# A later begin for the split of each expert's weights

**Profiler page.** One profiled execution on the slowest core, in us unless ns is written; L12 is line 12 of the kernel. 1 busy time (PEld: TensorE's weight loads), 2 busy tenths in 40 slices (PEclk: granted clock), 3 DMA queues, 4 the chain that ended last, 5 costly groups with the idle time before them and its releaser, 6 DMA issues.

```text
span 623.2 us, 14114 instructions
## 1 busy us (share of the span) xinstructions
PE 530.5 (85%) x3389; PEld 455.9 (73%) x3390; DVE 339.9 (55%) x814; ACT 262.4 (42%) x523; POOL 259.2 (42%) x450
## 2 busy tenths in 40 slices
PE   2589997898887840599999999699999999999993
PEld 1467786777776620488888888588888888888883
DVE  1447876776677448456534436644744643347431
ACT  1145564555554332446423325623633633236230
POOL 5221355345445462633534443254345254442222
PEclk9659999879889755699999999899999999999998
DMA  8630101001001016621111156326016111260000
GB/s 219 160 151 2 35 19 35 17 18 34 17 18 35 18 40 156 232 82 36 53 39 47 42 178 192 113 88 206 25 52 228 32 52 37 69 216 27 20 20 27
DMA packets 25604, 48.05 MB, mean 77 GB/s; under 512 B 10561, under 2 KB 18653, under 8 KB 25441
## 3 DMA queue, kind: packets, MB, share of 16 engines
q1 hardware_dynamic: 15552, 33.54, 17.0%
q0 software_dynamic: 7360, 13.19, 6.8%
q10 hardware_dynamic: 2656, 0.91, 0.8%
HBM read 39.30 MB, written 9.38 MB: 78 GB/s over the span
## 4 chain that ended last, share of the span: by engine, by line
PE 50%; DMA 5%; issue 5%; DVE 1%; ACT 0%; POOL 0%; SPq 0%; POOLq 0%; DVEq 0%; ACTq 0%
PE psum L1184 15%; PE psum L1185 15%; PE psum L1186 14%; PE psum L1214 4%; DMA split_w<-in_experts 3%; PE psum L1223 1%; DMA blk<-lists 1%; DMA rows<-z_rows,gather_at 0%; DMA so_far<-out_x,add_at 0%; DVE split_w L982 0%; DMA lists<-pair,pos 0%; ACT split_w L706 0%; POOL out_x L605 0%; DVE o_sb L997 0%; SPq L467 0%
## 5 line engine op out<-in xcount | busy, mean ns | idle before, releaser
L1184 PE MATMUL psum<-split_w,tb_hi 128*128 x288 | 117.7, 409 | 7.2 <-issue 5.3
L1185 PE MATMUL psum<-split_w,tb_hi 128*128 x288 | 113.6, 394 | 0.0
L1186 PE MATMUL psum<-split_w,tb_lo 128*128 x288 | 113.4, 394 | 0.0
L605 POOL DMA_INDIRECT out_x<-o_sb,add_at x36 | 37.3, 1035 | 133.8 <-DVE o_sb L997 132.2
L1184 PE MATMUL psum<-split_w,aT_hi 128*128 x288 | 85.2, 296 | 6.6 <-DVE aT_lo L1005 6.6
L1005 DVE TENSOR_TENSOR aT_lo<-psum,aT_hi 128x512 fp32r<-128x512 f32 x72 | 46.2, 683 | 67.0 <-ACT aT_hi L721 66.4
L1185 PE MATMUL psum<-split_w,aT_hi 128*128 x288 | 82.3, 286 | 0.0
L1186 PE MATMUL psum<-split_w,aT_lo 128*128 x288 | 82.0, 285 | 0.0
L982 DVE TENSOR_TENSOR split_w<-split_w (+1 forms) x48 | 55.9, 1220 | 30.5 <-ACT split_w L706 28.3
L1184 PEld LDWEIGHTS psum<-split_w,tb_hi 128*128 128x128 f32 x288 | 54.9, 191 | 18.7 <-issue 8.9
L1186 PEld LDWEIGHTS psum<-split_w,tb_lo 128*128 128x128 f32 x288 | 54.7, 190 | 11.7
(11 more groups left out here) (162 smaller groups left out, 973.5 us busy)
## 6 DMA issues: line engine op xcount, KB each, us to landing
split_w<-in_experts SPq DMA_DIRECT2D x28, 768.0 KB
split_w<-in_experts SPq DMA_DIRECT2D x1, 3072.0 KB
x_sb<-in_x SPq DMA_DIRECT2D x8, 256.0 KB, 5.5
z_rows<-rows SPq DMA_DIRECT2D x16, 128.0 KB
out_x<-x_sb SPq DMA_DIRECT2D x16, 128.0 KB
mask_raw<-in_mask ACTq DMA_DIRECT2D x2, 308.0 KB, 11.5
blk<-lists POOLq DMA_DIRECT2D x36, 1.0 KB
rows<-z_rows,gather_at POOLq DMA_INDIRECT x36
```

Source lines behind the costliest of these rows:

```text
L605: nc.gpsimd.indirect_dma_start(out_rows, bass.IndirectOffsetOnAxis(ap=add_at[:, c.par, :], axis=0), y[:, c.par, :], None, bounds_check=TOK ...
L1184: nc.tensor.matmul(dst, hi, w_hi, start=first, stop=False)
L1185: nc.tensor.matmul(dst, hi, w_lo, start=False, stop=False)
L1186: return nc.tensor.matmul(dst, lo, w_hi, start=False, stop=last)
```

**Old kernel.**

| what | value |
|---|---|
| time, median of 3 runs | 624.45 us (623.6 to 626.05) |
| the profiled execution: its own time, its span | 624.8 us, 623.2 us |
| PE busy | 530.5 us (85%) |
| DVE busy | 339.9 us (55%) |
| ACT busy | 262.4 us (42%) |
| PE in the chain that ended last | 50% |
| splits, VectorE (L982) | 48 subtractions, 55.9 us |
| splits, ScalarE (L706) | 48 casts, 47.2 us |
| PE waiting for aT_lo (L1005) | 6.6 us in 2 waits, longest 5.4 us |

**Reference program.**

```python
x = x + xattn(layernorm(x), ctx, ctx, mask, ...)
# inside the second layer:
h = x + einsum(layer_norm(x), attn_w)
t = layer_norm(h)
top_vals, top_idx = top_k(einsum('th,eh->te', t, gate_w), 2)
comb = ...                                # softmax of the two, at their experts
for e in range(8):
    g = einsum('th,ih->ti', t, gate_proj[e])      # 1024 x 256
    u = einsum('th,ih->ti', t, up_proj[e])        # 1024 x 256
    oe = einsum('ti,hi->th', silu(g) * u, down_proj[e])
    out = out + comb[:, e:e + 1] * oe
```

**Patch.**

`due` held, for every expert from 2 on, the smaller of `begins[e] - 1` and `begins[e-2] + 3`, where `begins` is the number of the expert's first block. Now it is `begins[e] - 1`. The split's first half so stands at the end of the iteration `begins[e] - 1`, its second half at the end of `begins[e]`.

```diff
             step(nc.vector.tensor_scalar(due[:, 0:EXPERTS - 2], begins[:, 2:EXPERTS], -1.0, None, ALU.add))
-            step(nc.vector.scalar_tensor_tensor(due[:, 0:EXPERTS - 2], begins[:, 0:EXPERTS - 2], 3.0, due[:, 0:EXPERTS - 2], ALU.add, ALU.min))
             coming = due[:, 0:EXPERTS - 2].unsqueeze(1).to_broadcast([1, J, EXPERTS - 2])
```

**Effect.** The edit cost 5.0% of the run time.

| kernel | median | ratio to the kernel before, 95% interval |
|---|---|---|
| before | 624.02 us | |
| after | 653.66 us | 1.0499 [1.0455, 1.0543] |

The profiled execution of after has a span of 653.7 us. First the views that answer the question where TensorE stands idle. This is the summary of waits of TensorE in the expert stage of after: what waited for what, us in total, times, longest.

A forecast was written before the change was run, and what follows sets the result against it. TensorE was taken to set the pace in the expert stage, one block after another. The sum was 624.45 - 7.3 (stall) + 23.4 (six waits) + 5.7 (clock) = 646.2 us, stated as 645.5 us, range 637 to 653.

The forecast's parts named there:

- TensorE will wait for the second half: Expert stage, next gate product: TensorE waits 4.6 us for VectorE's subtractions, perhaps 0.3 for waking, at each of six experts.
- The stall behind a load: Expert stage: TensorE's 5.41 us wait behind a split whose weights had not landed goes; together with clock about 7.3 us.
- A gap of 1.04 us of before: Ahead of the gate product: TensorE's 1.04 us gap is hidden inside each new wait, leaving 3.9 us net per expert.
- Where the clock falls: Behind each of six new TensorE waits: lower clock costs up to 1.9 us each; half counted, 5.7 us.
- The forecast way to the other side: ScalarE starts the second half earlier, finished before TensorE asks; only the stall goes, about 617 us; chance of faster 0.03.

**Why the prediction was right in direction and mechanism, and wrong in size.**

The main cause of the measured outcome: the second half of each split (three casts by ScalarE, three subtractions by VectorE) is finished about 4.9 us after TensorE wants the expert's first gate product, and TensorE waits for it at each of the six experts 2 to 7, 29.6 us together; behind every such wait it also works at the lower clock for a while, which costs 10.7 us together. With the splits begun one block earlier, and nothing else changed, the kernel took 617.5 us against 653.7.

- **TensorE will wait for the second half, 4.9 us at each of six experts (4.6 and 0.3 for waking).** Right: six waits, 4.86 to 5.01 us, 29.6 together against 29.4. The point at which TensorE comes free and the point at which VectorE's third subtraction ends could both be read in the kernel before, in an iteration where nothing hung on them.
- **The stall behind a load goes, 7.3 us with its clock.** Right: it is gone after the change. In the kernel before, the iteration that held it took 410.02 - 392.94 = 17.08 us from transposes to transposes, 7.6 more than an undisturbed one. The kernel with the splits two blocks ahead, which has neither stall nor waits, was 6.5 us faster than before (ratio 0.9883 [0.9822, 0.9944]). The two transposes in the timeline of before:

```profile
392.94 1.03 PE L1214 MATMUL psum<-ident,act 128*128 128x128 f32 x8
...
410.02 1.03 PE L1214 MATMUL psum<-ident,act 128*128 128x128 f32 x8
```

- **A gap of 1.04 us of before is hidden in each new wait, 6.2 us in all.** Too large: the summary of waits of the kernel before has six such gaps, of which the 1.8 us at the first block is in every version; the other five sum to 5.3 - 1.8 = 3.5 us (with the splits two blocks ahead six of them sum to 6.7 - 1.8 = 4.9, which takes 1.4 off what that kernel gains). One gap, the longest, was taken for all. This line of before shows it (us in total, times, longest):

```profile
PE psum L1184 <- issue: 5.3, 6, 1.8
```

- **Where the clock falls, up to 1.9 us are lost; I count half, 5.7 us for six.** This is the step that failed. The clock fell behind all six. From the end of a wait to the transposes it took 4.98, 4.61, 4.88, 4.39, 5.49 and 4.43 us, and 391.56 - 388.54 = 3.02 at full clock behind a gap of 0.62 us, in the kernel with the splits two blocks ahead: 28.8 - 6 x 3.02 = 10.7 us, 1.8 for each. The size had been read rightly; halving it was a hedge with no row behind it. The one stall of comparable length in the kernel before (5.41 us) had been followed by a low clock, and the forecast wait was only 0.5 us shorter.

By these numbers the sum runs: 624.0 - 7.6 + 29.6 - 3.5 + 10.7 = 653.2 us, and 653.7 were measured. The forecast of 645.5 us was short by 8.2 us: 5.0 in the clock, 2.7 in the gaps, and 0.7 dropped in the rounding down of the sum of 646.2; the other terms nearly cancel. The range ended at 653, and with the clock counted in full the same sum would have given about 652.

The forecast way to the other side, that the second half would be finished in time, did not come about: ScalarE's casts began at 360.23 us where TensorE was ready at 360.79. In this order of work they do not begin sooner: they stand in line behind ScalarE's copies of what TensorE transposes within the same iteration (to 358.66 us), and 1.57 us pass between those and the first cast.

That the waits are the chain of casts and subtractions, and not something fixed at a change of expert, is shown by the kernel whose gate product waits for four parts of six: two subtractions less, waits of 2.6 us instead of 4.9, and 635.6 us. That the clock hangs on TensorE's own idleness is shown by the kernel that filled the waits with idle products: clock 1.00 behind each of the six, and the iterations that hold them 11.2 us shorter together than with idle waits. Its total of 668.3 us was longer for a branch in every iteration, which cost 25.3 us in the 28 others.

The Trainium skill says under "TensorE: Matmul & The Clock Gate", Part 1, that the array runs at 1.2 GHz when it has been idle and at 2.4 GHz when it has been kept busy. The trace agrees: products follow every 0.43 us right behind a wait and every 0.23 us later.

What stays open: why the kernel before, and the one with the splits two blocks ahead, have a gap of about 0.6 to 1.0 us ahead of the gate product next to a second half of a split; and why a wait of 2.6 us is followed by a low clock in two cases of six. The gap is put down to nothing that the profile shows, and no run took it apart.

**What to carry to other kernels.**

Work that is placed just in time needs the time of its end, not of its begin, set against the time at which the consumer asks, and both can be read in the old trace at a place where nobody waits yet. Here one block (9.45 us) of lead was worth 36 us, and two blocks were better than the old rule too, because the old one began a split before its load had landed: too soon holds up the work queued behind the split, too late holds up the consumer. Count a TensorE wait of about 5 us with the low clock behind it in full (here 7 us, not 5), and split a wait so that each product waits only for what it reads (that alone took 18.1 us off: 635.6 against 653.7).

**What the runs showed of the hardware.**

- The clock behind a TensorE wait of 4.9 us fell in six of six cases, behind one of 2.6 us in two of six, with the same casts and subtractions around them. It fell with 209 GB/s of DMA traffic and with 26, and stayed at 1.00, with 200 GB/s too, when TensorE had products to run.
- A table read, one more wait and a branch not taken, added to TensorE's queue in every iteration, cost 0.9 us each time (10.35 against 9.45 us). The Trainium skill gives about 108 ns for a compare-and-branch ("Advanced Engine Details and Errata", Control Flow Timing); no run here has the branch alone, so what the rest of the 0.9 us is stays open.
